# A graph network on one core: ranking the edges by source in the first layer instead of in the preparation

## The edit

The ranking loop leaves the preparation. The preparation keeps group, place and entries of the first 261 columns (`out_group`, `out_place`, `out_entry`), and the first layer ranks one column a step, 248 columns in all. A column's membership row now goes through two matmuls into one PSUM bank in place of three into two banks. The first layer's end reads the lists back and stores the rows. Of the two gathered tiles GpSimd normalizes one, ScalarE the other. The first layer moves ahead of the general (unsorted) code, has semaphores of its own, and ends with a clear of them and a barrier.

```diff
+def ranked_columns(groups):
+    turns = (groups - PEEL * UN) // (7 * UN)
+    return PEEL * UN + turns * 7 * UN if turns > 0 else groups
 # build
         prepare_sorted(nc, locals())
+        layer_max_sorted(nc, locals())
...
-        layer_max_sorted(nc, locals())
         layer_gru_sparse(nc, locals())
 # prepare_sorted, VectorE (TensorE and GpSimd lose their parts of the ranking too)
-            with v.Fori(0, trips) as i:
...
+            link(V.tensor_copy(out_group[:, :], quot[:, 0:G]))
+            link(V.tensor_scalar(out_place[:, :], quot[:, 0:G], float(P), None, ALU.mult))
+            halves_of(cur[:, 1, 0:G], out_entry[:, :, 0], out_entry[:, :, 1])
+            link(V.tensor_scalar(out_entry[:, :, 2], loc[:, 0:G], 1.0, None, ALU.add))
 # layer_max_sorted, SyncE, behind its loop
+                for k in range(4):
+                    sp.wait_ge(d_scat[k], (COLUMNS_OUT + 3 - k) // 4 * 16)
+                    sp.sem_inc(S["go"], 1)
+                sp.dma_start(filled[:, :, :], out_lists[0:G * P, :].rearrange("(p g) e -> p g e", p=P)).then_inc(d_rows, 16)
+                sp.wait_ge(S["list_rows"], 1)
+                sp.dma_start(rows_dram[1].rearrange("(p g) i -> p g i", p=P), row_i[:, :, :]).then_inc(d_rows, 16)
 # GpSimd
-                    for q in range(3, 5):
+                    for q in range(4, 5):
                         G_.tensor_scalar(h[:, st.slot(2), q, :], xg[:, st.slot(4), q - 3, :], ...)
+                def scatter(st):
+                    after(pool, "slots", st)
+                    pool.sem_inc(S["go"], 1)
+                    pool.wait_ge(S["entries"], st.i * (SPAN // BATCH) + st.c // BATCH + 1)
+                    pool.sem_inc(S["go"], 1)
+                    G_.indirect_dma_start(out=out_lists[:, :], out_offset=bass.IndirectOffsetOnAxis(ap=slot_i[:, st.slot(4), 0:1], axis=0),
+                                          in_=entry[:, st.c // BATCH % 2, st.slot(BATCH), :], in_offset=None,
+                                          bounds_check=G * P - 1, oob_is_err=False).then_inc(d_scat[st.slot(4)], 16)
-                fixed_loop(pool, G, [(2, gather), (4, gathered_rows), (9, carried)], SPAN)
+                fixed_loop(pool, G, [(2, gather), (4, gathered_rows), (3, scatter, REST), (9, carried)], SPAN)
 # ScalarE
-                    for q in range(TILES):
+                    for q in range(TILES + 1):
+                        rows = x3[:, st.slot(UN), q, :] if q < TILES else xg[:, st.slot(4), q - TILES, :]
 # TensorE
+                def ranks(st):
+                    after(pe, "member", st)
+                    T.matmul(ps_r[:, 0:G], before[:, :], in_group[:, st.slot(4), 0:G], start=False, stop=False,
+                             skip_group_check=True).then_inc(S["ranks"], 1)
+                def counts(st):
+                    after(pe, "read", st)
+                    T.matmul(ps_r[:, 0:G], not_before[:, :], in_group[:, st.slot(4), 0:G], start=False, stop=False,
+                             skip_group_check=True).then_inc(S["last"], 1)
-                fixed_loop(pe, G, [(5, turn_rows), (7, results), (6, messages), (5, mlp), (6, turn_gains)], SPAN)
+                fixed_loop(pe, G, [(5, turn_rows), (7, results), (2, counts, REST), (1, ranks, REST), (6, messages), (5, mlp), (6, turn_gains)], SPAN)
 # VectorE
+                def members(st):
+                    after(v, "last", st, back=4)
+                    V.tensor_scalar(in_group[:, st.slot(4), :], iota_g[:, :], out_group[:, bass.ds(st.t, 1)], None, ALU.is_equal).then_inc(S["member"], 1)
+                def entries(st):
+                    if st.c % BATCH == 0:
+                        ...
+                        V.tensor_copy(entry[:, st.c // BATCH % 2, :, :], out_entry[:, bass.ds(st.t, BATCH), :]).then_inc(S["entries"], 1)
+                def read_ranks(st):
+                    after(v, "ranks", st)
+                    v.sem_inc(S["go"], 1)
+                    after(v, "slots", st, back=4)
+                    V.tensor_tensor_reduce(picked[:, st.slot(2), :], in_group[:, st.slot(4), 0:G], ps_r[:, 0:G], 1.0, 0.0, ALU.mult, ALU.add,
+                                           rank[:, st.slot(4), :]).then_inc(S["read"], 1)
+                def slots(st):
+                    after(v, "read", st)
+                    v.sem_inc(S["go"], 1)
+                    landed(v, d_scat, st, back=4)
+                    V.tensor_scalar(slot_i[:, st.slot(4), :], rank[:, st.slot(4), :], float(P - 1), out_place[:, bass.ds(st.t, 1)],
+                                    ALU.min, ALU.add).then_inc(S["slots"], 1)
-                fixed_loop(v, G, [(8, add_x), (4, scales, NEXT), (4, shifts, NEXT), (8, statistics1), (6, one_hot), (3, statistics), (6, run_maximum),
-                                  (6, gains), (3, averages, NEXT)], SPAN)
+                fixed_loop(v, G, [(8, add_x), (4, scales, NEXT), (4, shifts, NEXT), (8, statistics1), (0, members, REST), (6, one_hot),
+                                  (1, read_ranks, REST), (3, statistics), (6, run_maximum), (0, entries, REST), (6, gains), (2, slots, REST),
+                                  (3, averages, NEXT)], SPAN)
```

More of the change, by code:

```diff
@@ L150, in build @@
         other_i = sb("other_i", [P, 1], I32)
+        unfit_i = sb("unfit_i", [P, 1], I32)
+        out_group = sb("out_group", [P, G], F32)
+        out_place = sb("out_place", [P, G], F32)
+        out_entry = sb("out_entry", [P, G, 4], F16)
         prepare_sorted(nc, locals())
+        layer_max_sorted(nc, locals())
         with ExitStack() as unsorted:
@@ L579, in prepare_sorted @@
     ones_f, ones_b, ident_f, before, not_before = (env[k] for k in ("ones_f", "ones_b", "ident_f", "before", "not_before"))
[L580 to L584, removed]
+    looped, other_i, unfit_i = (env[k] for k in ("looped", "other_i", "unfit_i"))
+    out_group, out_place, out_entry = (env[k] for k in ("out_group", "out_place", "out_entry"))
     FAR = 1.0e6
@@ L665, in prepare_sorted @@
         in_first = sb("in_first", [P, G])
[L666 to L677, removed]
         sum_ps = ps("sum")
@@ L682, in prepare_sorted @@
         s_load, s_tmp, s_const, s_v, s_red, s_sum = (sem(q) for q in ("loaded", "pool_constants", "constants", "vector", "row_sums", "sums"))
-        s_kept, s_kmax, s_trips, s_fill, s_runs, s_span, s_in = (sem(q) for q in ("kept", "kept_max", "trips", "cleared", "runs_ready", "spans", "in_counts"))
+        s_kept, s_kmax, s_fill, s_runs, s_span, s_in = (sem(q) for q in ("kept", "kept_max", "cleared", "runs_ready", "spans", "in_counts"))
         s_start, s_before, s_at, s_first, s_turned, s_run_at = (sem(q) for q in ("row_starts", "rows_before", "rows_found", "runs_found", "runs_turned", "run_numbers"))
         s_stored, s_pieces, s_lists = (sem(q) for q in ("runs_stored", "runs_gathered", "in_lists_ready"))
-        s_zero, s_oh, s_rank, s_read, s_last, s_pos, s_chain = (sem(q) for q in ("sums_cleared", "onehot", "ranks", "read", "sums_final", "positions", "columns"))
-        s_scat = [sem(f"scattered{h}") for h in range(RING)]
-        s_out, s_go, s_filled, s_rows = sem("edges_out"), sem("go"), sem("lists_filled"), sem("rows_ready")
+        s_out, s_go = sem("lists_out"), sem("go")
         block = ctx.enter_context(nc.Block())
@@ L715, in _ @@
                     sp.dma_start(resets[g0:g1, :].rearrange("(c p) s -> p c s", p=p), reset_rows[0:p, c0:c0 + n, :]).then_inc(s_out, 16)
[L716 to L722, removed]
+            sp.wait_ge(s_fill, 16)
+            sp.sem_inc(s_go, 1)
+            sp.wait_ge(s_out, 32 * ((WHOLE > 0) + (LEFT > 0)))
             sp.sem_inc(s_go, 1)
@@ L766, in _ @@
                                           in_offset=bass.IndirectOffsetOnAxis(ap=run_at[0:p, c, k:k + 1], axis=0)).then_inc(s_pieces, 16)
[L767 to L776, removed]
         @block.tensor
@@ L799, in _ @@
             mm.then_inc(s_turned, 1)
[L800 to L826, removed]
         @block.vector
@@ L842, in _ @@
             link(V.memset(zero_c[:, :], 0))
-            link(V.memset(zero_g[:, :], 0.0))
-            link(V.memset(entries[:, :, 3], 0.0))
+            link(V.memset(out_entry[:, :, 3], 0.0))
             v.wait_ge(s_load, 48)
@@ L877, in halves_of @@
             def halves_of(of, high, low):
[L878 to L883, removed]
+                link(V.tensor_scalar(part_i[:, 0:G], of, 8, None, ALU.arith_shift_right))
+                link(V.tensor_copy(high, part_i[:, 0:G]))
+                link(V.tensor_scalar(part_i[:, 0:G], of, 255, None, ALU.bitwise_and))
+                link(V.tensor_copy(low, part_i[:, 0:G]))
+            v.wait_ge(s_const, 14)
             groups_of(df[:, :])
@@ L946, in _ @@
             link(V.tensor_tensor(quot[:, :], quot[:, :], over[:, :], ALU.add))
[L947 to L967, removed]
@@ L969, in _ @@
-            with v.Fori(0, trips) as i:
-                def columns(h):
-                    c0 = i * N + h * PART
```

(123 more changed lines are left out.)

44 lines of the change are left out of this document (10 added, 34 removed).

## The computation

```python
h = relu(layernorm(x))
m = relu(concat([h[dst], h[src] - h[dst]]) @ W1 + b1) @ W2 + b2
x = x + segment_max(m, dst)                        # first layer
h = relu(layernorm(x))
a_in  = segment_mean((h @ W_in.T + b_in)[src], dst)
a_out = segment_mean((h @ W_out.T + b_out)[dst], src)   # needs lists by source
x = x + gru(concat([a_in, a_out]), h)              # second layer
```

## Baseline

| what | value |
|---|---|
| median of 3 runs | 3286.92 us (3286.53 to 3290.49) |
| the profiled execution: its own time, its span | 3292.27 us, 3290.3 us |
| busy over the span: PE, DVE, ACT, POOL | 86%, 87%, 62%, 74% |
| first layer, 600 to 700 us: PE, DVE, ACT, POOL busy | 95.66, 91.69, 91.83, 86.49 us |
| the same stretch: granted clock of TensorE | 1.00 |
| 200 to 300 us (ranking): PE, DVE, ACT, POOL busy | 59.34, 61.56, 0.00, 76.23 us |
| the same stretch: granted clock of TensorE | 0.55 |
| first load of the first layer issued at | 467.36 us |

### Profiler output for the unedited kernel

How to read it: one execution, slowest core, us unless ns; L and a number is a source line. 1 busy time by engine, 2 the same in 40 slices (tenths; PEclk the granted TensorE clock), 3 DMA queues, 4 the chain that set the end, 5 groups by cost and what they waited for, 6 DMA issues and landing times. The chain is left out here.

```text
span 3290.3 us, 82422 instructions
## 1 busy us (share of the span) xinstructions
PE 2823.5 (86%) x17489; PEld 1809.0 (55%) x17489; DVE 2864.6 (87%) x11028; ACT 2049.6 (62%) x4445; POOL 2446.0 (74%) x2888
## 2 busy tenths in 40 slices
PE   1355529999999999999939999999999999999998
PEld 0122217777777777777725555555555555555554
DVE  8866649998899899899959999999999999999998
ACT  0000009988999899899926666666666666666665
POOL 1477748888888788788838777777777777777774
PEclk9855559999999999999969999999999999999999
DMA  0000015555555555555626666666656666566564
GB/s 22 13 1 1 1 49 165 181 177 174 175 179 182 167 180 181 169 180 182 183 72 168 166 168 167 167 164 165 166 167 167 166 162 167 167 167 166 162 168 124
DMA packets 551493, 472.74 MB, mean 144 GB/s; under 512 B 255762, under 2 KB 524833, under 8 KB 551176
## 3 DMA queue, kind: packets, MB, share of 16 engines
q1 hardware_dynamic: 493128, 365.94, 38.4%
q0 software_dynamic: 58048, 103.50, 11.8%
HBM read 313.07 MB, written 156.06 MB: 143 GB/s over the span
## 5 line engine op out<-in xcount | busy, mean ns | idle before, releaser
L2597 POOL DMA_INDIRECT s_rows<-h_dram,s_idx x1044 | 996.2, 954 | 293.2 <-issue 255.6
L2214 POOL DMA_INDIRECT m_xg<-in_x_dram,m_lst x522 | 508.0, 973 | 138.5 <-issue 80.0
L2717 PE MATMUL sp_g<-s_wb,s_hT 128*128 128x512 f16 x2349 | 608.7, 379 | 0.0
L2730 PE MATMUL sp_g<-s_proj,s_onehot 128*128 128x384 f16 x3132 | 594.1, 326 | 0.0
L2730 PEld LDWEIGHTS sp_g<-s_proj,s_onehot 128*128 128x128 f16 x3132 | 306.3, 98 | 172.0
L2705 PE MATMUL sp_p<-s_wq,s_dT 128*128 128x384 f16 x1566 | 344.6, 329 | 45.1 <-DVE s_proj L2840 19.1
L2644 ACT ACTIVATE s_ru<-sp_g,s_unscale 128x768 f32<-128x768 f32 x261 | 235.2, 901 | 189.8 <-PE sp_g L2730 188.4
L2274 ACT ACTIVATE m_h1s<-m_x1s,m_nm,m_rs 128x128 f32<-128x128 f32 x783 | 328.0, 488 | 2.0 <-DVE m_nm L2388 2.0
L2251 ACT ACTIVATE m_h<-m_x,m_nm,m_rs 128x128 f32<-128x128 f32 x783 | 328.4, 493 | 0.5 <-DVE m_nm L2388 0.5
L2245 ACT ACT_TABLE_LOAD x1 | 1.3, 1283 | 482.0 <-DVE m_mv L2374 482.0
L773 POOL DMA_INDIRECT lists_src<-p_ent,p_pos x240 | 237.7, 990 | 79.6 <-issue 69.2
(11 more groups left out here) (288 smaller groups left out, 6984.0 us busy)
## 6 DMA issues: line engine op xcount, KB each, us to landing
m_x<-in_x_dram SPq DMA_DIRECT2D x261, 192.0 KB, 3.1
h_dram<-m_h1s SPq DMA_DIRECT2D x261, 192.0 KB
q_dram<-m_q_rows SPq DMA_DIRECT2D x261, 192.0 KB
s_h_rows<-h_dram SPq DMA_DIRECT2D x261, 192.0 KB
s_q_rows<-q_dram SPq DMA_DIRECT2D x261, 192.0 KB
out_dram<-s_out_rows SPq DMA_DIRECT2D x261, 192.0 KB
s_erow<-lists_src SPq DMA_DIRECT2D x261, 128.0 KB
m_reset<-resets SPq DMA_DIRECT2D x261, 64.0 KB
```

Source lines behind the costliest of these rows:

```text
L2214: G_.indirect_dma_start(out=xg[:, st.slot(4), q, :], out_offset=None, in_=x[:, :], in_offset=bass.IndirectOffsetOnAxis(ap=lst[:, st.slot(U ...
L2597: G_.indirect_dma_start(out=rows[:, s4, q, :], out_offset=None, in_=h1_dram[0:G * GROUP, :], in_offset=bass.IndirectOffsetOnAxis(ap=idx[:, ...
L2717: T.matmul(bank[:, t, :], hT[:, st.slot(4), of, t * P:(t + 1) * P], wb[:, w, :], start=(q == 0), stop=False, skip_group_check=True)
L2730: mm = T.matmul(ps_g[s2][:, t, 0:H3], onehot[:, st.slot(4), k, t * P:(t + 1) * P], proj[:, s2, k, w, :], start=False, stop=(k == 1 and w = ...
```

## Forecast, written ahead of the run

The prediction took GpSimd's scatters to pace the preparation's ranking, and VectorE's work plus waits to set the first layer's group. Its terms summed as 3287 - 303 + 243 + 12 = 3239 us; it predicted 3238 us, range 3190 to 3295.

## Timing with the edit

The edit hardly moved the run time (+0.36%).

| | before | after |
|---|---|---|
| median | 3286.73 us (3286.16 to 3290.95, 6 runs) | 3298.91 us (3296.35 to 3303.58, 6 runs) |
| ratio | | 1.0036, 95% interval 1.0023 to 1.0049 |
| profiled execution: its own time, its span | 3292.27 us, 3290.3 us | 3298.16 us, 3296.1 us |

The kernel became 12 us slower by the medians (3298.91 - 3286.73), or 0.36%.

What follows compares the result with a forecast made beforehand.

Steps and rivals of the forecast that it cites:

- Removed from the preparation: Preparation: without the ranking at GpSimd's scatter pace, its last store comes near 144 us instead of 446.8, about 303 us removed.
- The ends and the barrier: End of the first layer: reading back and storing the filled lists, with one more barrier, adds 12 us.
- A group of the first layer: First layer: a group takes about 5.4 us, 1.0 us more, which over 248 columns adds 243 us.
- the wait for the ranks: First layer: VectorE's read of the ranks stands behind TensorE's results of the same turn, costing 0.2 to 0.4 us.
- VectorE's new work: First layer, each group: 0.6 us for membership row and rank read, 0.15 us for slots and entries, making 4.85 us.
- The way of the loop: First layer: TensorE's results start only once VectorE's averages have passed through ScalarE, and the ranks' read waits behind them.
- GpSimd was held to be close to full: First layer: GpSimd gains a 1.29 us scatter, loses a 0.45 us normalized tile, and needs about 5.15 us a group.
- ScalarE's extra tile: First layer: ScalarE takes one more normalized tile, 0.45 us, and stays under the group's time.
- strongest way to the other side: First layer: the wait through TensorE closes a four-engine loop, 5.7 us a group, kernel about 3318 us; slower by over 0.2%: 0.11.

## Afterwards

### Why the prediction was wrong

The forecast was 3238 us and clearly faster; it is 3299 us, 0.36% slower than before. The three terms forecast were -303, +243 and +12 us; the traces have -308.7, +313.8 and +0.7 us. So the first layer is wrong by 71 us, and 17 us of other errors hid a part of that. Point by point:

- Removed from the preparation: 303 us forecast. The last store came at 446.8 us before and at 138.1 us after, 308.7 us earlier. Right, mechanism and size: 302.3 us of it is VectorE turning to the pieces at 123.2 instead of 425.6 us, and 6 us is the read-back of the lists, which left the preparation.
- The ends and the barrier: 12 us forecast. The two gaps around the first layer grew by 0.7 us together: reading the lists back takes 4 us behind the layer, and the rest of the two gaps became 3 us shorter. Overrated, on the harmless side.
- A group of the first layer: 5.4 us forecast against 4.4 us, 243 us in all (1.0 us for 248 columns is 248 us, and the terms add up to 5.35 us; these slips are small). It takes 5.68 us against 4.44 us, and the layer 313.8 us more. **This is the step that failed, and its main term is the wait for the ranks.** It had been seen (the read stands behind TensorE's results of the same turn) but was put at 0.2 to 0.4 us, by no row. In turns with nothing else in the way it is 0.55 us, and what it costs is measured: with the two ranking matmuls issued ahead of the results, and nothing else changed, the wait is 0.0, a group takes 5.15 us, and the kernel 3175.9 us. The wait costs 123 us, 0.50 us a column; without it the change would have won 3.4%. With the matmuls one place further back, behind the messages, VectorE waited 0.97 us in a plain turn and the kernel took 3462.9 us, in part because TensorE's clock fell in some turns.
- VectorE's new work: 0.75 us forecast, 0.84 us measured (busy for 4.91 us of a group against 4.07 us). A further 0.15 us of waiting ahead of the averages (30.3 us over 208 groups) had no term at all; it was 0.04 us before (8.8 us over 222 groups), and 0.06 us with the ranking left out (14.1 us over 219). The forecast had 4.85 us of work, 0.2 us for the deviation and 0.3 us for the ranks, 5.35 us; the trace has 4.91 us of work and 0.77 us of idle time.
- The way of the loop: the forecast led it through VectorE's averages and ScalarE. There are two ways of nearly the same length, that one and the direct one from VectorE's sum to TensorE's results, which end 0.07 us apart. With ScalarE's gain rows taken ahead of its deviation the kernel took 3297.7 us, 1.2 us less, and TensorE waited 0.52 us as before, for the sum.
- GpSimd was held to be close to full, at 5.15 us a group. Without the scatter the changed kernel took 3294.3 us, a group still 5.78 us with the pauses of the loop: GpSimd had slack. ScalarE's extra tile was held harmless, and nearly was: with all the ranking left out and the tile kept on ScalarE a group took 4.44 us from 600 to 700 us, as before the change, but ScalarE was busy for 97% of that, and the whole layer was 17 us longer than before the change.
- The forecast's strongest way to the other side was just this: the wait closes a loop, 5.7 us a group, 3318 us. The closed loop was right, and 5.7 us is what the trace shows (5.68 us); 3318 us is still 19 us too much, by the terms for the preparation and the ends above all. But all of being slower was given a chance of 0.11. The mistake was to add the wait to VectorE's work at a guess and not to follow the chain with the rows at hand: the sum starts, TensorE's results start 0.67 us later and hold it for 1.5 us, two matmuls of 0.11 us each follow with their latency, and the read begins 2.75 us after the sum (from 769.77 us to 772.52 us), while VectorE has only 2.2 us to put between the two.

The main cause of the measured outcome: the preparation gave 309 us, and the ranking took 298 us of the 314 us that the first layer lost (with the ranking left out altogether, the second layer began 298 us earlier). 123 us of these are a wait made by the place of the two ranking matmuls in TensorE's program order. The rest, 175 us or 0.7 us a column, goes with VectorE's own work on an engine that had been busy for 4.07 us of 4.44 us; that is argued from its busy time, 4.81 us of 5.15 us with the wait gone. Some 28 us of the 175 went when GpSimd's scatter was left out as well. The Trainium skill says in "PSUM — Partial Sum Buffer", section "Engine vs sequencer instructions", that the queues of VectorE, ScalarE and GpSimd are strictly first in, first out and that matmuls start and complete in program order. By that rule a short matmul whose operand is long ready waits behind the longer ones ahead of it. The trace agrees: the membership row was written a turn earlier (at 765.73 us, used at 772.05 us), TensorE sat idle for 0.51 us ahead of its results, and the ranking matmuls came only behind them.

What stays open: which of the ranking's steps makes the 0.15 us ahead of the averages was not taken apart, who has the 17 us that the layer keeps without the ranking neither, and that GpSimd's transfer costs about 0.1 us a group once the loop is open is shown by a single run.

### What to carry to other kernels

When a short job with producer and consumer on two engines is put into a full software pipeline, write down for each engine where in the turn it stands, and sum the chain from the consumer's engine and back to it within one turn; what exceeds the work that lies between the two is added to every turn, as 0.55 us was here with no engine more than 88% busy. A matmul whose operand is ready should be issued in the idle time ahead of the one that waits, not behind it. And moving work out of a stretch whose engines are at most 76% busy into a stage whose engines are 86 to 96% busy was far from free: the preparation spent 1.29 us a column, the first layer 1.20 us as the change was written (298 us over 248 columns), and 0.7 us in the better order.

### What was not expected of the hardware

TensorE's granted clock fell to its lower level (1.2 GHz of 2.4 GHz; 0.63 and 0.52 in two windows of 2 us) for parts of single turns in the kernel with the ranking matmuls behind the results and the messages, where TensorE was busy for 147 of 200 us and had idle stretches in every turn: 1.40, 1.08, 1.47 and 0.93 us busy in the 2 us windows that hold them. The mean clock from 600 to 800 us was 0.96 there, against 1.00 in the changed kernel, which was busy for 160 of 200 us (0.98 to 1.00 in the next three stretches of 200 us). Such a turn is dear in a closed loop, since the results lie on it: the wait went from 0.97 to 2.66 us. The 27 turns with such a wait add 42 us of the 58 us by which that kernel missed its expected time; what brings the clock down in some turns and not in others was not tested.
